# Output-state terms as 64-row differences, run in pairs, and another order of the seven products

### What is the reference?

```python
xn = layernorm(x)                                  # x: [8, 4096, 2048] f32
a = tanh(xn @ Wa.T + ba); b = tanh(xn @ Wb.T + bb)  # [B, T, 64]
h[t] = a[t] * h[t-1] + b[t]                         # scan over T -> hs
attn = xn + hs @ Wout.T + bout                      # Wout: [2048, 64]
scale = mean(|W|); w_t = clip(round(W / scale), -1, 1)   # W: [2048, 2048]
ffn = xn @ (w_t * scale).T + bias
y = x + attn + ffn
```

### What was edited?

- The order of the products in a pair changes. A11*B11 and S2*T2 now follow each other on bank X, and A12*B21 (bank Z, the other half of tile a's left columns) moves from the second place to the sixth.
- The state of tile b enters X first (hb_l, left columns, in slot 0) and then as right minus left columns of Wout (hb_d); GpSimd makes that difference of the weights once, in place.
- VectorE makes hx = hs(a) - hs(b) after each scan; ScalarE writes it twice, to rows 0 to 63 and 64 to 127. Two matmuls of 64 rows, one on each half of the rows and each with a bank of its own, add hx * Wout to the two Z banks, and two more to the two X banks. All four stand in one place, `differences`, after A12*B21. Per pair that makes four 65-row state matmuls and four of 64 rows, instead of eight.
- The stores follow the new order: b's halves go out after units 7 and 9, a's left half after unit 11 (it was after unit 3, ahead of both transposes) and so behind both transposes of the next tiles, a's right half after unit 13 as before.

```diff
--- before.py
+++ after.py
@@ -57,10 +57,11 @@
 
 
 
-SLOTS = [("X", "A11", "B11", None, 0, 0), ("Z", "A12", "B21", "ha0", 0, 0),
-         ("X", "S2", "T2", None, 1, 0), ("Y", "S3", "T3", None, 1, 1),
-         ("X", "S1", "T1", "hb1", 1, 1), ("Y", "A22", "T4", "hb0", 1, 0),
-         ("X", "S4", "B22", "hd", 0, 1)]
+SLOTS = [("X", "A11", "B11", "hb_l", 0, 0), ("X", "S2", "T2", None, 1, 0),
+         ("Y", "S3", "T3", None, 1, 1), ("X", "S1", "T1", "hb_d", 1, 1),
+         ("Y", "A22", "T4", None, 1, 0), ("Z", "A12", "B21", "hd", 0, 0),
+         ("X", "S4", "B22", None, 0, 1)]
+ZSLOT = 10
 NSL = 2 * len(SLOTS)
 
 
@@ -73,7 +74,7 @@
 
     if t < 4:
         return 1 + max(i for i, (tt, _) in enumerate(PLAIN) if tt == t)
-    return unit_no(t // 2, 3 if t % 2 == 0 else 11)
+    return unit_no(t // 2, ZSLOT + 1 if t % 2 == 0 else 9)
 
 
 
@@ -136,7 +137,7 @@
         tot = sb("tot", [128, 1], F32)
         scl = sb("scl", [128, 1], F32)
         inv = sb("inv", [128, 1], F32)
-        ninv = sb("ninv", [128, 1], F32)
+        hx = sb("hx", [64, TT], F32)
         bst = sb("bst", [128, 2 * 24], F32)
         mv = sb("mv", [128, 4 * 2], F32)
         msq = sb("msq", [128, 2], F32)
@@ -162,6 +163,7 @@
         s_wabl = sem("s_wabl")
         s_wol = sem("s_wol")
         s_wo2 = sem("s_wo2")
+        s_wd = sem("s_wd")
         s_brow = sem("s_brow")
         s_ms = sem("s_ms")
         s_aa = sem("s_aa")
@@ -312,13 +314,13 @@
                 if m < NP:
                     load(2 * m + 1)
                     load(2 * m)
-                store(a, 0, HD, unit_no(p, 3))
-                store(b, HD, D, unit_no(p, 9))
+                store(b, HD, D, unit_no(p, 7))
                 if m < NP:
                     turn(2 * m + 1)
-                store(b, 0, HD, unit_no(p, 11))
+                store(b, 0, HD, unit_no(p, 9))
                 if m < NP:
                     turn(2 * m)
+                store(a, 0, HD, unit_no(p, 11))
                 if p + 1 < NP:
                     store(a, HD, D, unit_no(p, 13))
                 else:
@@ -388,10 +390,10 @@
                                    unit_no(n - 2, NSL - 1))
                 i = n % 2
                 if n >= 2:
-                    scalar.activation(hD[0:64, i * TT:(i + 1) * TT], hs[:, 0:TT],
-                                      AF.Identity, bias=0.0, scale=inv[0:64, :])
-                    scalar.activation(hD[64:128, i * TT:(i + 1) * TT], hs[:, TT:2 * TT],
-                                      AF.Identity, bias=0.0, scale=ninv[0:64, :])
+                    for half in range(2):
+                        scalar.activation(hD[64 * half:64 * (half + 1),
+                                             i * TT:(i + 1) * TT], hx[:, :],
+                                          AF.Identity, bias=0.0, scale=inv[0:64, :])
                 scalar.activation(hA[0:64, 2 * i * TT:2 * (i + 1) * TT], hs[:, :],
                                   AF.Identity, bias=0.0, scale=inv[0:64, :]
                                   ).then_inc(s_hsb, 1)
@@ -477,8 +479,10 @@
                 if n >= 1:
                     vector.wait_ge(s_hsb, n)
                 vector.tensor_tensor_scan(hs[:, :], sa[:, :], sb0[:, :], h_in[:, 0:1],
-                                          OP.mult, OP.add).then_inc(s_scan, 1)
+                                          OP.mult, OP.add)
                 vector.drain()
+                vector.tensor_tensor(hx[:, :], hs[:, 0:TT], hs[:, TT:2 * TT],
+                                     OP.subtract).then_inc(s_scan, 1)
                 vector.tensor_copy(h_in[:, 0:1], hs[:, 2 * TT - 1:2 * TT])
 
             def add_to(out, b):
@@ -598,9 +602,6 @@
                     stats(3)
                 elif c == 13:
                     scan(0)
-                elif c == 9:
-                    vector.tensor_scalar(ninv[:, :], inv[:, :], -1.0, None, OP.mult
-                                         ).then_inc(s_inv, 1)
 
                 if c + 2 in RND_DVE:
                     rounded(c + 2)
@@ -734,6 +735,7 @@
                 _, lname, rname, state, _, _ = SLOTS[k // 2]
                 b = slot_bank(p, k)
                 h = k % 2
+                i = p % 2
                 tensor.wait_ge(s_ev, used[b])
                 used[b] = unit_no(p, k)
                 if p == 2 and rname[0] == "T":
@@ -746,34 +748,38 @@
                     ins = tensor.matmul(bank(b), left(p, lname, c), right(rname, c, h),
                                         start=(fresh and c == 0),
                                         stop=(state is None and c == HC - 1),
-                                        skip_group_check=not fresh)
-                i = p % 2
+                                        skip_group_check=True)
+                if state == "hd":
+                    if h == 1:
+                        differences(p)
+                    return
                 if state is not None:
                     tensor.wait_ge(s_hsb, p + 1)
-                if state == "ha0":
-                    ins = tensor.matmul(bank(b), hA[:, 2 * i * TT:(2 * i + 1) * TT],
-                                        wocv[:, h * QW:(h + 1) * QW],
-                                        start=False, stop=True,
-                                        skip_group_check=not fresh)
-                elif state == "hb0":
+                    lo = 0 if state == "hb_l" else HD
+                    if p == 2 and state == "hb_d":
+                        tensor.wait_ge(s_wd, 1)
                     ins = tensor.matmul(bank(b), hA[:, (2 * i + 1) * TT:2 * (i + 1) * TT],
-                                        wocv[:, h * QW:(h + 1) * QW],
-                                        start=False, stop=True,
-                                        skip_group_check=not fresh)
-                elif state == "hb1":
-                    ins = tensor.matmul(bank(b), hA[:, (2 * i + 1) * TT:2 * (i + 1) * TT],
-                                        wocv[:, HD + h * QW:HD + (h + 1) * QW],
-                                        start=False, stop=True,
-                                        skip_group_check=not fresh)
-                elif state == "hd":
-
-                    if p == 2:
-                        tensor.wait_ge(s_wo2, 32)
-                    ins = tensor.matmul(bank(b), hD[:, i * TT:(i + 1) * TT],
-                                        wo2[:, h * QW:(h + 1) * QW],
-                                        start=False, stop=True,
-                                        skip_group_check=not fresh)
+                                        wocv[:, lo + h * QW:lo + (h + 1) * QW],
+                                        start=False, stop=True, skip_group_check=True)
                 ins.then_inc(s_unit, 1)
+
+            def differences(p):
+
+
+                i = p % 2
+                if p == 2:
+                    tensor.wait_ge(s_wo2, 64)
+                for h in range(2):
+                    tensor.matmul(bank(slot_bank(p, ZSLOT + h)),
+                                  hD[64 * h:64 * (h + 1), i * TT:(i + 1) * TT],
+                                  wo2[64 * h:64 * (h + 1), 0:QW], start=False, stop=True,
+                                  skip_group_check=True).then_inc(s_unit, 1)
+                tensor.wait_ge(s_ev, unit_no(p, 7))
+                for h in range(2):
+                    tensor.matmul(bank(slot_bank(p, h)),
+                                  hD[64 * h:64 * (h + 1), i * TT:(i + 1) * TT],
+                                  wo2[64 * h:64 * (h + 1), QW:HD], start=False,
+                                  stop=False, skip_group_check=True)
 
             tensor.wait_ge(s_idn, 16)
             turn(0, 0)
@@ -912,8 +918,15 @@
 
             g.wait_ge(s_unit, 14)
             g.wait_ge(s_T, 8)
-            g.dma_start(out=wo2[0:64, :], in_=wo_d[:, HD:D]).then_inc(s_wo2, 16)
-            g.dma_start(out=wo2[64:128, :], in_=wo_d[:, HD:D]).then_inc(s_wo2, 16)
+            for h in range(2):
+                for half in range(2):
+                    lo = half * HD + h * QW
+                    g.dma_start(out=wo2[64 * h:64 * (h + 1), half * QW:(half + 1) * QW],
+                                in_=wo_d[:, lo:lo + QW]).then_inc(s_wo2, 16)
+
+            g.wait_ge(s_unit, NPL)
+            g.tensor_tensor(wocv[:, HD:D], wocv[:, HD:D], wocv[:, 0:HD],
+                            OP.subtract).then_inc(s_wd, 1)
             for t in ORD[TURNED + 2:]:
                 chain(t, t)
 
```

### What does the profiler show before the change?

How to read it: one execution, slowest core, us unless ns; L and a number is a source line. 1 busy time by engine, 2 the same in 40 slices (tenths; PEclk the granted TensorE clock), 3 DMA queues, 4 the chain that set the end, 5 groups by cost and what they waited for, 6 DMA issues and landing times.

```text
span 528.2 us, 8046 instructions; the slowest of 8 cores (524.6 to 528.2 us)
## 1 busy us (share of the span) xinstructions
PE 465.0 (88%) x2323; PEld 223.9 (42%) x2323; DVE 338.1 (64%) x515; ACT 224.4 (42%) x210; POOL 149.4 (28%) x389
## 2 busy tenths in 40 slices
PE   0030489999999999999999999999999999999997
PEld 0020135455454545454545445454545454545443
DVE  2544389977787574939294857576766658583643
ACT  0377496765707061534434252616170706162000
POOL 0500136737014150606051423233232415050000
PEclk9999999999999999999999999999999999999999
DMA  8999692462866749584847475857577775844213
GB/s 220 333 344 340 223 245 108 144 177 84 176 199 159 241 131 266 115 244 136 199 163 193 174 192 185 218 182 199 200 165 233 151 249 129 270 120 120 120 42 119
DMA packets 71934, 99.14 MB, mean 188 GB/s; under 512 B 56978, under 2 KB 56978, under 8 KB 65874
## 3 DMA queue, kind: packets, MB, share of 16 engines
q1 hardware_dynamic: 71328, 97.53, 61.8%
q0 software_dynamic: 416, 1.05, 1.4%
q10 hardware_dynamic: 148, 0.05, 0.0%
HBM read 52.48 MB, written 33.55 MB: 163 GB/s over the span
## 4 chain that ended last, share of the span: by engine, by line
PE 51%; DMA 16%; POOLq 8%; SPq 8%; DVE 5%; issue 5%; ACT 4%; DVEq 2%; POOL 1%; ACTq 0%
PE pu L746 38%; DMA sx<-x 9%; DMA wbuf<-wt 7%; PE pu L718 5%; SPq L282 4%; DVE bst L469 4%; POOLq L885 3%; SPq L274 3%; PE pab L705 3%; POOLq L881 2%; ACT wbuf L427 1%; DVEq L471 1%; POOLq L875 1%; ACT wbuf L359 1%; POOLq L894 1%
## 5 line engine op out<-in xcount | busy, mean ns | idle before, releaser
L485 DVE SCALAR_TENSOR_TENSOR sx<-pu,scl,sx 128x512 f32<-128x512 f32 x211 | 155.0, 748 | 99.2 <-PE pu L746 48.9
L746 PE MATMUL pu<-wbuf 128*128 128x512 f16 x896 | 204.7, 379 | 0.3 <-issue 0.3
L746 PE MATMUL pu<-wbuf,xnT 128*128 128x512 f16 x672 | 154.2, 379 | 0.5 <-DVE sx L485 0.5
L746 PEld LDWEIGHTS pu<-wbuf 128*128 128x128 f16 x896 | 87.4, 98 | 104.0 <-issue 1.2
L469 DVE BATCH_NORM_STATS2 bst<-sx 128x6 f32<-128x512 f32 x128 | 78.9, 679 | 48.3 <-DMA sx<-x 48.3
L746 PEld LDWEIGHTS pu<-wbuf,xnT 128*128 128x128 f16 x672 | 65.5, 98 | 80.5 <-issue 1.4
L872 POOL TENSOR_SCALAR uu<-mv 128x1 f32<-128x1 f32 (+1 forms) x30 | 8.8, 295 | 234.8 <-DVE mv L473 216.6
L359 ACT ACTIVATE wbuf<-sx,nmr,yr 128x1024 f16<-128x1024 f32 x52 | 61.6, 1230 | 15.7 <-POOLq L894 13.5
L367 ACT ACTIVATE sx<-sx,nmr,p1r 128x2048 f32<-128x2048 f32 x32 | 66.8, 2092 | 2.5 <-ACT wbuf L359 0.4
L718 PE MATMUL pu<-wbuf,xnT 128*128 128x512 f16 x240 | 56.4, 379 | 1.2 <-DVE wbuf L590 1.2
L883 POOL TENSOR_SCALAR msq<-yr,uu 128x1 f32<-128x1 f32 x96 | 47.5, 496 | 16.4 <-issue 16.4
(11 more groups left out here) (66 smaller groups left out, 302.0 us busy)
## 6 DMA issues: line engine op xcount, KB each, us to landing
sx<-x SPq DMA_DIRECT2D x32, 1024.0 KB, 7.5
y<-sx SPq DMA_DIRECT2D x63, 512.0 KB, 4.0
wbuf<-wt SPq DMA_DIRECT2D x15, 1024.0 KB, 30.5
wbuf<-wl SPq DMA_DIRECT2D x2, 512.0 KB, 32.4
xnT<-wbuf SPq DMA_TRANSPOSE x52, 3.3
wab_s<-wab POOLq DMA_DIRECT2D x1, 512.0 KB, 14.2
y<-sx SPq DMA_DIRECT2D x2, 256.0 KB, 2.5
wocv<-wo POOLq DMA_DIRECT2D x1, 256.0 KB, 17.2
```

The costliest lines, as they stand in the source:

```text
L485: vector.scalar_tensor_tensor(out, bank(b), scl[:, :], out, OP.mult, OP.add).then_inc(s_ev, 1)
L746: ins = tensor.matmul(bank(b), left(p, lname, c), right(rname, c, h), start=(fresh and c == 0), stop=(state is None and c == HC - 1), skip ...
```

### How long did it take before?

| | us |
|---|---|
| median of 3 runs (range) | 534.64 (529.76 to 539.51) |
| the profiled execution, own time | 529.89 |
| its span, slowest core (all: 524.6 to 528.2) | 528.2 |
| PE busy | 465.0 (88%) |
| VectorE busy | 338.1 (64%) |
| ScalarE busy | 224.4 (42%) |
| GpSimd busy | 149.4 (28%) |

### What was predicted before the run?

The prediction took the loop of loads to set the period after the change: 529.9 us plus 18 us (12 pairs at 1.5 us), less about 2 us of TensorE's gain, gives 546 us, range 525 to 560.

### Did it help?

Change in run time: +3.8%.

The changed kernel takes 552.46 us (median of 6 runs, 547.98 to 599.15) against 532.77 us for the kernel before; the ratio, which like every ratio below leaves disturbed runs such as the longest out (the medians in us do not), is 1.0378 (95% interval 1.0343 to 1.0413): 3.8% slower. The profiled execution took 547.98 us, the least of the six; its slowest core spans 546.3 us (before: 528.2 us), 18.1 us more.

What follows compares the result with a forecast made beforehand.

Steps and rivals of the forecast that it cites:

- a second loop: Load, statistics, GpSimd's chain, normalizing, transposes, store, next load: almost as long as TensorE's pair, sets the period after the change.
- TensorE bounds the kernel before: From pair 2 on, product matmuls hardly ever wait: 0.5 us of idle in 672; a matmul costs 0.216 us.
- Two 64-row matmuls at once: State matmuls: if two run at once, 0.43 us a pair go, 6 us over 14 pairs, less weight loading and mode changes.
- The moved store: Between last transpose and loads: another 0.5 MB ahead of the load costs up to 2.6 us, perhaps 1.5, in 12 pairs.
- VectorE's late takes: VectorE's takes start later behind the late statistics, while S2*T2 needs A11*B11's bank right after it; no size of its own.
- The sum: Whole kernel: 529.9 us plus 18 us for 12 pairs' loads, less about 2 us kept of TensorE's gain: 546 us.
- the oversized rest: The sum's loop cost over 12 pairs: 18 us, less about 2 us kept of TensorE's gain.
- The way to the other side: Transfers overlap and VectorE catches up in idle time, so TensorE stays the bound: 6 us remain, 524 us.

### Why was the prediction right, and where a term was off?

The forecast was 546 us, slower, because a second loop sets the pace; measured were 552.46 us, 3.8% slower. (The forecast stood on the profiled execution's 529.89 us, the median before came out at 532.77, so 2.9 of the 6.5 us that it fell short are the base's.) The main cause is the store of tile a's left half, moved to behind the transposes and right ahead of the next loads of x. Alone, in the kernel before, this move makes it 2.2% slower (interval 1.7 to 2.8); put ahead of the transposes again in the changed kernel, it gives 1.5 points of the 3.8 back. The second cause is a stall where pair 2 starts; with the scan of that pair put earlier as well, another 1.3 points go, and the start of the pair, 4.5 us shorter, shows 0.8 of them.

- *TensorE bounds the kernel before, and a loop of load, statistics, reciprocal root, normalizing, transposes, store and load is almost as long, without slack.* Right on the slowest core. There VectorE stood for a load in each of twelve pairs (2.1 to 5.1 us), ScalarE waited for GpSimd's chain and the transposes for ScalarE, and the chain of waits was only half TensorE's. That the loads follow each other every 27.85 us, and the shortest pair takes 27.67, shows little by itself, since loads and pairs keep step in the long run. On four of the eight cores VectorE stood for loads only 2.4 to 5.3 us in all: there the loop did have some slack.
- *Two 64-row matmuls at once save up to 0.43 us a pair, less what the change between whole and half rows costs.* Right in kind: they run two at a time, and four cost 0.63 us instead of 0.86, a gain of 0.23 us (shortest pair 27.44 instead of 27.67). The Trainium skill's page "TensorEngine Tiling (Array Packing)", under Key Properties, says that different tiles can work in parallel and that changing the tiling mode drains TensorE; the trace agrees with the first, and the 0.2 us over the two matmul times that the four would need fits the second without showing its cause. The gain is 3.2 us in 14 pairs; the profiled slowest core shows hardly any of it, since in eight of its twelve pairs TensorE waits. Where it hardly waits the gain is seen: with the store put back and the scan earlier the fastest core took 523.2 us, before 524.6.
- *The moved store adds up to 2.6 us, perhaps 1.5, to the loop in each of 12 pairs.* The mechanism was right and the term somewhat too large: the loads' interval rose by 1.15 us in the changed kernel and by 1.06 with the store moved alone (mean of the cores). Single pairs mislead here: in those looked at, the statistics began 1.55 us (store alone) and 1.73 us (changed kernel) later after the load's issue, but over twelve pairs and eight cores the first load landed only 0.84 and 0.98 us later than the 7.03 us of before. The first pairs don't pay either: on the slowest core the first two intervals behind the start are the shortest there are, 27.44 us. Over 12 pairs the loss, with the gain on the matmuls already off it, was 13.1 us on the slowest core, where the sum has 18 less 2.
- *VectorE's late takes (its adding of a finished bank, which frees the bank) stop TensorE, since S2\*T2 wants A11\*B11's bank at once.* Late takes it was, 10.5 us on the mean of the cores where there were 0.2, but at another place: all 65 waits on the eight cores stand before the first unit of the next pair, on the bank of unit 10, which VectorE takes only after it has made two of the next pair's sums. With that take put first, most of the waits moved to S2\*T2 and the time stayed at 3.96% above the kernel before; in the kernel before with the store moved alone, 46 of 50 stood before A22\*T4. Which bank stops TensorE made no difference that these runs show.
- *The sum.* It missed one term: the states of pair 2 are wanted two units (one slot) earlier, in slot 0, which cost 4.9 us on the slowest core: 3.08 us of waiting and a stretch at half clock behind it, eight matmuls in 3.20 us instead of 1.89. That VectorE's scan took 2.05 us there and not 0.73 was part of it: GpSimd's new subtraction of the output weights ran beside it. The Trainium skill's "GPSIMD Engine Reference", under Specifications, says that the two engines share their SBUF interfaces and contend when a VectorE instruction has two SBUF inputs; the trace agrees, and the scan made earlier took 0.74 us. The missing 4.9 us and the oversized rest (16 for 13.1) partly cancelled: that the total came out closer than its terms is luck.
- *The way to the other side, the transfers overlap and 6 us remain.* It didn't happen. Even with the store put back and the scan earlier the kernel stayed 0.95% above the kernel before.

What stays open is that last 0.95% (interval 0.51 to 1.38; with the takes of units 10 and 11 put first as well 0.52, interval 0.33 to 0.72). The new order of products alone, with the old states and the store ahead of the transposes, costs 0.41% (0.26 to 0.55). That the rest is the loop, which at 28.05 us is longer than TensorE's 27.44 us pair, fits the waits that are left, but no run took the loop's length away to show it.

### What carries over to other kernels?

When an engine that is always busy and a loop of transfers have the same period, a saving on the engine is worth little and a transfer more in the loop is paid nearly every turn: find the loop by the wait that recurs each turn (here the statistics for their load) on every core, not in one pair alone, and follow it round before touching the order of an in-order queue. A reordering moves the first use of a value as well as the steady state: check the first turn, where nothing has been made ahead. If a wait moves when its releaser is made faster, the engine is paced by something further back.

### What did the runs show that was not expected?

- The granted clock fell even behind short waits: after 1.98 and 3.08 us of idle in a dense stream the next stretch ran at 0.55, and eight matmuls took 3.34 and 3.20 us instead of 1.89. Not always: after 2.80 us on another core of the changed kernel, and after 1.67 us in the kernel with the takes first, eight took the usual 1.89.
- A VectorE scan of 64x256 took 2.05 us beside a GpSimd subtraction of 65x1024 in bf16, and 0.73 us alone.
- The two transposes of a tile took 3.0 us to issue in the middle with a megabyte of stores just ahead (changed kernel with the store put back), and 2.5 us with one store of 512 KB ahead; in the kernel before with the new order alone, which has the megabyte too, they took 2.7 us.
